# Quantised network, pass 2: blocks of neighbouring groups, six rotating output banks, and a part of the last adds on GpSimd

## Chip, cores and metric

One NeuronCore of a Trainium2 chip runs the kernel. The metric is the device time of one execution in microseconds (us), and the median of several executions is compared. The engines are TensorE (PE in the profile, its weight loads PEld), VectorE (DVE), ScalarE (ACT), GpSimd (POOL) and SyncE (SP), whose queue starts most transfers.

## What is computed

Two layers, each x = x + ffn(cond(x)), on x of 16 x 256 tokens with 256 features. The change concerns only the last step, a two-layer network on quantised activations and weights:

```python
def quant_act_uint8(x):
    s = max(max(x), EPS) / 255
    return clip(round(x / s), 0, 255) * s, s

def quant_linear(x, w, b):
    xq, s_in = quant_act_uint8(x)
    wq, s_w = quant_weight_int8_perchannel(w)
    bq = round(b / (s_in * s_w)) * (s_in * s_w)
    return einsum('btd,fd->btf', xq, wq) + bq

h = relu(quant_linear(y, w1, b1))        # 256 -> 1024
x = x + quant_linear(h, w2, b2)          # 1024 -> 256
```

The scale of the second quantisation needs the largest value of h over all tokens, so that h has to be complete once before any of it can be quantised.

## The kernel before

The 4096 tokens are eight groups of 512. The 1024 hidden features are eight chunks f of 128 (FC = 8). The quantised network comes last in the kernel, in `ffn_pe`, `ffn_act`, `ffn_dve` and `ffn_pool`, one program for each engine; the order on each engine is written out, and semaphores join them.

Pass 1 finds the largest h. A unit (n, f) is the product of w1's chunk f with the two groups 2n and 2n + 1: 128 features by 1024 tokens, in two PSUM banks; three pairs of banks take turns. `SUM_UNITS` is the order of the 32 units. VectorE reduces each to its maximum per feature (L1542). A unit with `is_held(n)`, which is n odd (groups 2, 3, 6 and 7), is first copied by ScalarE into SBUF (L1478): VectorE reduces the copy, the bank is free after the copy, and pass 2 can use the copy again. Between the units ScalarE also quantises four of the groups (L1465) and copies transposed groups (L1458).

After the maximum is known, pass 2 goes through five blocks, each with all eight chunks: three of two groups and two of one group.

```python
BLOCKS = ((0, 2), (1, 3), (4, 6), (5,), (7,))
OUT_BANK = (4, 4, 4, 4, 6)
```

For a chunk, TensorE recomputes the sums of the group that was not kept (`hidden`, L1426, 512 columns into one of four rotating banks, four units ahead). ScalarE applies scale, bias and ReLU, group by group, from the bank or from the kept copy, 512 columns each, and writes float16 (L1496). VectorE rounds and clips the chunk in place (its own `hidden`, L1560). TensorE adds the chunk's eight products with w2 into the block's output banks (`output`, L1438), four halves of two tiles each, banks 4 to 7.

When a block's last chunk is in, VectorE, during the next block, multiplies each half by its scale out of PSUM (`scaled`, L1575) and adds to it (`added`, L1587): for groups 0 to 3 the second bias, for groups 4 to 7 x with the bias already in it (`x_with_bias`, L1592). At the start of a block VectorE does the two scalings ahead of the quantising of the same step. Groups 0 to 3 leave by a transfer of GpSimd's queue that accumulates into the output (L1659); the halves of groups 4 to 7 leave by SP's queue, in order (L2141).

Of the kernel before, what the change touches and what calls it, by code (L numbers as in the profile page):

```python
# [17 lines left out]
P = 128  # L18
# [115 lines left out]
BLOCKS = ((0, 2), (1, 3), (4, 6), (5,), (7,))  # L134
HELD_SUMS = {2: (0, 0), 3: (0, 1), 6: (1, 0), 7: (1, 1)}
HIDDEN = [(i, f) for i in range(len(BLOCKS)) if BLOCKS[i][0] not in HELD_SUMS for f in range(FC)]
OUT_BANK = (4, 4, 4, 4, 6)
# [14 lines left out]
def is_held(n):  # L152

    return n % 2 == 1
# [8 lines left out]
def held_upto(u):  # L163

    return sum(is_held(n) for n, f in SUM_UNITS[:u])

def written_upto(i, f):

    return sum(FC * len(b) for b in BLOCKS[:i]) + f * len(BLOCKS[i])


def halves_upto(i):

    return sum(2 * len(b) for b in BLOCKS[:i])

# [19 lines left out]
def build_program(nc, zT, xn, h0T, WT, b_row, alphaT, gate_wT, gate_b, w1T, b1T, w2T, b2, rwT, rtwT, rbias,  # L197
                  sw1T, sw3T, sw2T, rw1T, rw2T, fw1n, fb1T, fw2n, fb2, const, pads_d, rows_d, results_d, mrows_d, mresults_d, rweights_d, out):
    ctx = ExitStack()
    with ctx:  # L200
# [18 lines left out]
        def carve(a):  # L219
# [3 lines left out]
            def part(n, dt=F32):  # L223
# [46 lines left out]
                for a in (xsn_flat, work[:, 3072:3072 + GROUPS // 2 * GT * MROW])]  # L270
# [50 lines left out]
                  for a in (xsn_flat[:, 0:2 * GT * D], xsn_flat[:, 2 * GT * D:4 * GT * D], stage_flat, wq_words, hid_words)]  # L321
        hid1_words = hid1.rearrange("p s c n -> p (s c n)").bitcast(F32)
        held_sums = [[work[:, 1024 * f:1024 * (f + 1)] for f in range(FC)],
                     [a[:, 1024 * n:1024 * (n + 1)] for a, count in ((stage_flat, 2), (hid1_words, 2), (xsn_flat, 4))
                      for n in range(count)]]
# [200 lines left out]
        ob = sem("ob")  # L526

# [830 lines left out]
        def ffn_pe(pe):  # L1358
# [17 lines left out]
            def sums(u):  # L1376
# [3 lines left out]
                if u >= 3:  # L1380
                    if is_held(SUM_UNITS[u - 3][0]):
                        pe.wait_ge(ia_held, held_upto(u - 2))
                    else:
                        pe.wait_ge(ia_mx, u - 2)
# [27 lines left out]
            hidden_users = {b: ("sums", len(SUM_UNITS) - 1 + b // 2) for b in range(4)}  # L1412
            out_users = {}
            at = {"halves": 0}

            def hidden(h):

                if h >= len(HIDDEN):
                    return
                b, (i, f) = h % 4, HIDDEN[h]  # L1420
                kind, n = hidden_users[b]
                pe.wait_ge(ia_mx if kind == "sums" else hb_h, n)
                hidden_users[b] = ("block", written_upto(i, f) + 1)
                g = BLOCKS[i][0]
                for k in range(DC):
                    last = pe.matmul(ps[:, b], w1qT[:, k, f * P:(f + 1) * P],  # L1426
                                     yqT[:, k, GN * g:GN * (g + 1)], start=(k == 0), stop=(k == DC - 1))
                last.then_inc(hb_ps, 1)

            def output(i, f):  # L1430

                first, halves = OUT_BANK[i], 2 * len(BLOCKS[i])
                pe.wait_ge(hb_qd, FC * i + f + 1)
                for h in range(halves):
                    if f == 0 and first + h in out_users:
                        pe.wait_ge(ob_s, out_users[first + h])
                    for q in (2 * h, 2 * h + 1):
                        last = pe.matmul(ps[:, first + h, (q % 2) * D:(q % 2 + 1) * D],  # L1438
                                         V[i % 2][:, f, q * P:(q + 1) * P], w2qT[:, f], start=(f == 0 and q % 2 == 0),
                                         stop=(f == FC - 1), skip_group_check=True)  # L1440
                    if f == FC - 1:
                        last.then_inc(ob_ps, 1)
                        at["halves"] += 1
                        out_users[first + h] = at["halves"]

            for h in range(4):
                hidden(h)
            largest(1)
            for i in range(len(BLOCKS)):
                for f in range(FC):  # L1450
                    hidden(FC * i + f + 4)
                    output(i, f)

        def ffn_act(act):
# [18 lines left out]
            for u, (n, f) in enumerate(SUM_UNITS):  # L1473
                if u in QUANTISED_AT:
                    quantised(QUANTISED_AT[u])
                if is_held(n):
                    act.wait_ge(ia_ps, u + 1)
                    act.activation(held_sums[n // 2][f], banks(u), ACT.Copy).then_inc(ia_held, 1)  # L1478
# [4 lines left out]
            units = 0  # L1483
            for i in range(len(BLOCKS)):
                for f in range(FC):
                    for m, g in enumerate(BLOCKS[i]):
                        if g in HELD_SUMS:
                            n, half = HELD_SUMS[g]
                            src = held_sums[n][f][:, GN * half:GN * half + GN]
                        else:  # L1490
                            src = ps[:, units % 4]
                            units += 1
                            act.wait_ge(hb_ps, units)
                        if i >= 2 and f == 0 and m == 0:
                            act.wait_ge(ob_ps, halves_upto(i - 1))
                        act.activation(V16[i % 2][:, f, m * GN:(m + 1) * GN], src, ACT.Relu, scale=sc1[:, f:f + 1],  # L1496
                                       bias=fb1[:, f:f + 1]).then_inc(hb_h, 1)
# [8 lines left out]
        def ffn_dve(dve):  # L1506
# [28 lines left out]
            for u, (n, f) in enumerate(SUM_UNITS):  # L1535
                if is_held(n):
                    dve.wait_ge(ia_held, held_upto(u + 1))
                    src = held_sums[n // 2][f]
# [18 lines left out]
            def hidden(i, f):  # L1557
                n = len(BLOCKS[i]) * GN
                dve.wait_ge(hb_h, written_upto(i, f) + len(BLOCKS[i]))
# [901 lines left out]
```

## Time and profile before

| | us |
|---|---|
| median of three runs | 1105.56 (1105.12 to 1106.73) |
| span of the profiled execution | 1104.6 |
| median above that span | 0.96 |
| pass 1 begins, first reduction | 1008.0 |
| pass 2 begins, first activation | 1049.65 |

The profiled execution's own time is its span, from the first to the last instruction; what the runs show beyond it lies outside that span. Moments in the text, such as 1049.65, are microseconds from the start of the span.

### The profile page before, as it was taken

Reading aid. Unit: us, or ns where it says so; the run is one execution under the profiler, and the core shown is the slowest. Engines: PE = TensorE matmul, PEld = TensorE weight load, DVE = VectorE, ACT = ScalarE, POOL = GpSimd, SP = SyncE. Lnnn points to the kernel's source line nnn. Section 1 sums busy time; section 2 is a strip of 40 time slices with the busy share of each in tenths; the row PEclk is TensorE's granted clock in tenths of the full one; section 3 lists DMA queues with packets and bytes.
Section 4 is the critical chain, followed back from the end, with each engine's and each line's share of the span. In section 5 each row is a group of like instructions: output and inputs, shape, how many; then the busy total and the mean of one; then the engine's idle time right before and its main releaser. Section 6 shows DMA issues by size and latency. Waiting matters only on the chain.

```text
span 1104.6 us, 29578 instructions
## 1 busy us (share of the span) xinstructions
PE 954.1 (86%) x9653; PEld 751.4 (68%) x9663; DVE 771.6 (70%) x2791; ACT 541.7 (49%) x1764; POOL 371.9 (34%) x412
## 2 busy tenths in 40 slices
PE   6777777777777699999999999996789999897787
PEld 5566665666656588888888888886455666574354
DVE  5676767767677676889655566654673688778977
ACT  4555555555555433333334334334643656536496
POOL 1001121211212346743334233332477767721000
PEclk9999999999999999999999999998899999998999
DMA  8322332323223445954643443544635778682024
GB/s 233 107 83 75 98 99 79 116 78 100 94 78 116 106 84 105 209 104 93 147 69 57 63 67 59 66 70 95 211 106 185 184 179 205 157 297 94 1 39 115
DMA packets 136267, 124.91 MB, mean 113 GB/s; under 512 B 80162, under 2 KB 115747, under 8 KB 135939
## 3 DMA queue, kind: packets, MB, share of 16 engines
q1 hardware_dynamic: 115010, 83.36, 29.2%
q0 software_dynamic: 21120, 39.77, 16.0%
q8 instruction: 80, 1.31, 0.5%
q14 instruction: 57, 0.46, 0.1%
HBM read 62.88 MB, written 56.87 MB: 108 GB/s over the span
## 4 chain that ended last, share of the span: by engine, by line
PE 62%; DVE 17%; ACT 11%; issue 6%; DMA 3%; POOL 1%; SPq 0%; DVEq 0%; ACTq 0%; POOLq 0%
PE ps L1706 17%; PE ps L1716 16%; PE ps L2349 8%; PE ps L833 8%; DVE ps L2276 6%; PE ps L2354 5%; ACT work L2200 4%; ACT ps L2195 4%; DVE imax L1542 3%; PE ps L1438 2%; PE ps L2319 2%; PE ps L2327 1%; DMA mresults<-lane,mdest 1%; PE ps L1426 1%; POOL mresults L1642 1%
## 5 line engine op out<-in xcount | busy, mean ns | idle before, releaser
L1735 ACT ACTIVATE lane<-ps,b_now 128x256 f32<-128x256 f32 (+1 forms) x312 | 140.7, 454 | 239.8 <-PE ps L1706 225.2
L1706 PE MATMUL ps<-lane,W 128*128 128x256 f16 (+1 forms) x1872 | 198.3, 265 | 1.6 <-issue 1.0
L1716 PE MATMUL ps<-W,lane 128*128 x1704 | 192.7, 273 | 0.5 <-DVE lane L1814 0.5
L1706 PEld LDWEIGHTS ps<-lane,W 128*128 x1872 | 171.1, 98 | 24.8 <-issue 4.2
L1716 PEld LDWEIGHTS ps<-W,lane 128*128 128x128 f16 x1704 | 165.6, 98 | 21.5 <-issue 1.2
L1896 POOL DMA_INDIRECT results<-lane,dest x71 | 113.8, 1603 | 193.3 <-DVE lane L1800 137.1
L2349 PE MATMUL ps<-work 128*128 128x16 f16 x2048 | 98.9, 177 | 86.1 <-ACT work L2200 85.4
L2349 PEld LDWEIGHTS ps<-work 128*128 128x128 f16 x2048 | 76.3, 107 | 137.8 <-ACT work L2200 136.4
L1814 DVE TENSOR_TENSOR lane<-lane 128x256 f16<-128x256 f32 (+1 forms) x312 | 125.6, 403 | 10.8
L1866 POOL DMA_INDIRECT rows<-work,slot_of x64 | 63.4, 990 | 156.4 <-DVE ps L2276 152.5
L1812 DVE CAST lane<-lane 128x256 f16<-128x256 f32 (+1 forms) x312 | 91.4, 293 | 20.4 <-ACT lane L1735 20.1
L2292 DVE TENSOR_TENSOR work<-ps,work 128x32 f16<-128x32 f32 x256 | 48.9, 191 | 78.3 <-ACT ps L2202 78.1
L2319 PE MATMUL ps<-work 128*128 128x128 f32 x256 | 98.3, 490 | 5.7 <-DVE work L2240 4.9
L2276 DVE TENSOR_TENSOR_SCAN ps<-ps,work 128x64 f32<-128x64 f32 x256 | 76.4, 298 | 31.2 <-ACT ps L2195 8.2
L2259 DVE SCALAR_TENSOR_TENSOR work<-ps,alpha,work 128x16 f32<-128x16 f32 x510 | 93.2, 224 | 0.0
L833 PE MATMUL ps<-W,work 128*128 128x512 f16 x384 | 92.2, 388 | 0.9 <-DVE W L1229 0.7
L2195 ACT ACTIVATE ps<-ps 128x32 f32<-128x32 f32 x256 | 46.6, 182 | 94.4 <-PE ps L2354 94.4
L1800 DVE SCALAR_TENSOR_TENSOR lane<-ps,b_now 128x512 f32<-128x512 f32 (+1 forms) x39 | 25.1, 643 | 89.7 <-PE ps L1716 89.7
L2200 ACT ACTIVATE work<-ps 128x32 f16<-128x32 f32 x256 | 50.5, 197 | 75.1 <-DVE ps L2276 71.5
L1642 POOL DMA_INDIRECT mresults<-lane,mdest x71 | 70.6, 995 | 28.7 <-issue 17.4
L2190 ACT ACTIVATE W<-stage 128x128 f16<-128x128 f32 x256 | 78.7, 308 | 0.0
L2300 DVE SCALAR_TENSOR_TENSOR W<-stage,W 128x128 f16<-128x128 f32 x256 | 71.4, 279 | 0.0
(299 smaller groups left out, 1549.9 us busy)
## 6 DMA issues: line engine op xcount, KB each, us to landing
stage<-in_w1T SPq DMA_DIRECT2D x16, 512.0 KB, 3.9
stage<-in_w2T SPq DMA_DIRECT2D x16, 512.0 KB, 4.1
b_now<-in_b SPq DMA_DIRECT2D x39, 128.0 KB, 3.1
W<-mrows SPq DMA_DIRECT2D x16, 260.0 KB
work<-in_zT SPq DMA_DIRECT2D x32, 128.0 KB, 2.3
results<-in_xn SPq DMA_DIRECT2D x32, 128.0 KB
W<-results SPq DMA_DIRECT2D x16, 256.0 KB, 3.8
W<-mresults SPq DMA_DIRECT2D x4, 1024.0 KB, 8.7
```

Of the source, the lines that this page charges most:

```text
L833: last = pe.matmul(dst, lhs(a, k), rhs(b, k), start=(n == 0 and k == ks[0]), stop=(n == 2 and k == ks[-1]))
L1706: last = pe.matmul(ps[:, f % 4, 0:wide], of_e(W1[:, bass.ds(e, 1), a, k, f * P:(f + 1) * P]), xrows[:, b, k], start=(i == 0 and k == 0), s ...
L1716: last = pe.matmul(ps[:, 4 + q, 0:D], hid[:, a, f, q * P:(q + 1) * P], of_e(W2[:, bass.ds(e, 1), b, f]), start=(i == 0 and f == 0), stop=( ...
L1735: act.activation(v4[:, f % 4, 0:wide], ps[:, f % 4, 0:wide], ACT.Relu, bias=b1_now[:, p, f:f + 1], scale=A_SCALE / W_SCALE).then_inc(l1_v, 1)
L1812: dve.tensor_copy(hi, v).then_inc(split0, 1)
L1814: dve.tensor_tensor(lo, v, hi, ALU.subtract).then_inc(l1_hid, 1)
L1896: pool.indirect_dma_start(out=results_d, in_=obuf[:, p, q], in_offset=None, compute_op=ALU.add, out_offset=bass.IndirectOffsetOnAxis(ap=de ...
L2200: act.activation(hring[:, j % 2, 0, :, c:c + BATCH], u[:, :, :, 1], ACT.Tanh, scale=0.5)\
L2259: dve.scalar_tensor_tensor(zs[:, j % 2, c // BATCH, k, :, 1], h[:, k], alpha[:, k:k + 1], z[:, j, k, c:c + BATCH], ALU.mult, ALU.add).then ...
L2276: dve.tensor_tensor_scan(ps[:, 5, 0:2 * DB], ps[:, 6, 0:2 * DB], zs[:, j % 2, s % STEPS_PER_TILE].rearrange("p c b v -> p (c b v)"), 0.0, ...
L2319: pe.matmul(dst, wz[:, k, cols], z[:, slot, k, :], start=(k == 0), stop=False, skip_group_check=True)
L2349: pe.matmul(ps[:, b + m, c:c + BATCH], w[:, k, m * P:(m + 1) * P], hring[:, prev, 0, k, pc:pc + BATCH], start=False, stop=False, skip_grou ...
```

## The change

The blocks are now four pairs of neighbouring groups. Which units are kept changes to a checkerboard of n and f, so that in every block four chunks are kept for both groups and four have to be recomputed for both; `chunk_at` orders the chunks of a block so that a kept one and a recomputed one alternate. ScalarE's activation now takes a whole chunk of 1024 columns in one instruction. The recomputed chunk has one pair of banks (0 and 1). The outputs have six (2 to 7), which the halves use in rotation. In each step of a block the outputs of the first group are followed by the outputs of the second group for the chunk before. VectorE quantises ahead of the scalings. Of the last eight halves, GpSimd adds x with the bias to the first six (`pool_adds`); SP waits for GpSimd or VectorE accordingly.

```diff
-BLOCKS = ((0, 2), (1, 3), (4, 6), (5,), (7,))
-OUT_BANK = (4, 4, 4, 4, 6)
+BLOCKS = ((0, 1), (2, 3), (4, 5), (6, 7))
+HALVES = 4
+OUT_BANKS = 6
+def out_bank(i, h):
+    return 2 + (HALVES * i + h) % OUT_BANKS
...
-def is_held(n):
-    return n % 2 == 1
+def is_held(n, f):
+    return (n + f) % 2 == 0
+def chunk_at(i, j):
+    return j ^ (i % 2)
+MADE_AGAIN = [(i, chunk_at(i, j)) for i in range(len(BLOCKS)) for j in range(1, FC, 2)]
...
+def pool_adds(i, h):
+    return HALVES * (i - 2) + h + 1 if i == 2 or (i == 3 and h < 2) else 0
...
+            def made_again(c):
+                if c:
+                    i, j = divmod(2 * c - 1, FC)
+                    pe.wait_ge(hb_h, FC * i + j + 1)
+                else:
+                    pe.wait_ge(ia_mx, len(SUM_UNITS) - 1)
+                i, f = MADE_AGAIN[c]
+                for m, g in enumerate(BLOCKS[i]):
+                    for k in range(DC):
+                        last = pe.matmul(ps[:, m], w1qT[:, k, f * P:(f + 1) * P],
+                                         yqT[:, k, GN * g:GN * (g + 1)], start=(k == 0), stop=(k == DC - 1))
...
+            def output(i, j, m):
+                f = chunk_at(i, j)
+                pe.wait_ge(hb_qd, FC * i + j + 1)
+                for h in (2 * m, 2 * m + 1):
+                    if j == 0 and HALVES * i + h >= OUT_BANKS:
+                        pe.wait_ge(ob_s, HALVES * i + h - OUT_BANKS + 1)
...
-            for h in range(4):
-                hidden(h)
+            made_again(0)
             largest(1)
             for i in range(len(BLOCKS)):
-                for f in range(FC):
-                    hidden(FC * i + f + 4)
-                    output(i, f)
+                for j in range(FC):
+                    c = FC // 2 * i + j // 2 + 1
+                    if j % 2 and c < len(MADE_AGAIN):
+                        made_again(c)
+                    output(i, j, 0)
+                    if j:
+                        output(i, j - 1, 1)
+                output(i, FC - 1, 1)
...
+                    if is_held(i, f):
+                        src = held_sum(i, f)
+                    else:
+                        src = ps[:, 0:2].rearrange("p b n -> p (b n)")
+                        act.wait_ge(hb_ps, FC // 2 * i + j // 2 + 1)
+                    if i >= 2 and j == 0:
+                        act.wait_ge(ob_ps, halves_upto(i - 1))
+                    act.activation(V16[i % 2][:, f], src, ACT.Relu, scale=sc1[:, f:f + 1], bias=fb1[:, f:f + 1])\
+                       .then_inc(hb_h, 1)
...
+                for j in range(FC):
+                    hidden(i, j)
+                    if j < 2:
+                        scaled(i - 1, 2 * j)
+                        scaled(i - 1, 2 * j + 1)
+                    elif j < 6 and not pool_adds(i - 1, j - 2):
+                        added(i - 1, j - 2)
+                    elif i < 3 and j == 6:
+                        x_with_bias(ADDED + 1 + i)
+            for h in range(HALVES):
                 scaled(len(BLOCKS) - 1, h)
+                if not pool_adds(len(BLOCKS) - 1, h):
+                    added(len(BLOCKS) - 1, h)
...
+            for i in (2, 3):
+                for h in range(HALVES):
+                    if pool_adds(i, h):
+                        g, q = BLOCKS[i][h // 2], 2 * (h % 2)
+                        th = late_out[:, g - ADDED, q:q + 2]
+                        pool.wait_ge(ob_s, halves_upto(i) + h + 1)
+                        pool.wait_ge(xb_ready, g - ADDED + 1)
+                        pool.tensor_tensor(th, th, x1[:, GT * g + q:GT * g + q + 2], ALU.add).then_inc(ob_pool, 1)
             pool.wait_ge(out_done, 16 * ADDED)
```

## Rows read from the trace of the kernel before

**Rows 1.** Busy time (and instructions) of each engine in stretches, then granted clock, DMA.

```profile
1007.50:1047.00 39.50, 33.02 (x175) 15.04 (x175) 36.70 (x33) 25.00 (x26) 4.16 (x4) 0.97 0.00 0
...
1051.60:1062.40 10.80, 10.65 (x71) 7.72 (x74) 7.94 (x14) 10.80 (x17) 0.00 (x0) 0.87 0.01 2
...
1086.00:1099.60 13.60, 10.69 (x79) 6.88 (x77) 10.92 (x29) 9.45 (x13) 0.00 (x0) 1.00 0.38 130
```

**Rows 2.** Order of time, ScalarE, pass 2: start, length, line; the idle time before.

```profile
1049.65 0.78 ACT L1496 ACTIVATE W<-ps,fb,sc 128x512 f16<-128x512 f32 x1 [7.29 <-DVE fb L1555]
...
1060.60 0.79 ACT L1496 ACTIVATE W<-ps,fb,sc 128x512 f16<-128x512 f32 x1
...
1071.53 0.82 ACT L1496 ACTIVATE W<-ps,fb,sc 128x512 f16<-128x512 f32 x1
...
1082.47 1.61 ACT L1496 ACTIVATE W<-ps,fb,sc 128x512 f16<-128x512 f32 x2
```

**Rows 3.** The chain that ended last, one step of a wide block.

```profile
1056.59 0.43 PE ps L1426 x2
1057.02 0.87 PE ps L1438 x8
```

**Rows 4.** Order of time, TensorE: a block border, and the narrow blocks.

```profile
1064.25 0.99 PE L1438 MATMUL ps<-lane,W 128*128 128x256 bf16 x6 [0.70 <-DVE W L1560]
1065.44 0.39 PE L1438 MATMUL ps<-lane,W 128*128 128x256 bf16 x2 [0.20 <-DVE W L1575]
...
1095.14 0.61 PE L1438 MATMUL ps<-lane,W 128*128 128x256 bf16 x4 [1.36 <-DVE W L1560]
```

**Rows 5.** Order of time, all engines, the last 8 us.

```profile
1096.75 2.79 PE L1438 MATMUL ps<-lane,W 128*128 128x256 bf16 x24 [0.19 <-DVE W L1560]
1099.36 0.69 DVE L1575 TENSOR_TENSOR work<-ps,W 128x512 f32<-128x512 f32 x1 [1.59 <-PE ps L1438]
1100.09 0.69 DVE L1587 TENSOR_TENSOR work<-work,W 128x512 f32<-128x512 f32 x1
1100.70 0.68 DVE L1575 TENSOR_TENSOR work<-ps,W 128x512 f32<-128x512 f32 x1
1101.41 0.69 DVE L1587 TENSOR_TENSOR work<-work,W 128x512 f32<-128x512 f32 x1
```

**Rows 6.** Order of time, VectorE, pass 1: the fourth reduction and the last three.

```profile
1013.79 1.22 DVE L1542 TENSOR_REDUCE imax<-work 128x1 f32<-128x1024 f32 x1 [0.92 <-ACT work L1478]
...
1043.53 3.48 DVE L1542 TENSOR_REDUCE imax<-ps 128x1 f32<-128x1024 f32 x3
```

**Rows 7.** Order of time, ScalarE, pass 1: its first copy of kept sums.

```profile
1012.74 1.01 ACT L1478 ACTIVATE work<-ps 128x1024 f32<-128x1024 f32 x1
```

**Rows 8.** Instruction groups by form, ScalarE: count, busy us, mean ns of one.

```profile
L1496 ACT ACTIVATE W<-ps,fb,sc 128x512 f16<-128x512 f32 x32 | 25.6, 801 | 10.3 <-DVE fb L1555 7.3 <-PE ps L1426 3.0
...
L1469 ACT ACTIVATE W<-W,round,inv 128x1024 f16<-128x1024 f32 x1 | 1.2, 1242 | 4.5 <-DVE inv L1516 4.5
```

**Rows 9.** Instruction groups by form, VectorE, pass 2.

```profile
L1560 DVE TENSOR_SCALAR W<-W 128x1024 bf16<-128x1024 f16 x24 | 10.1, 420 | 4.3 <-ACT W L1496 4.1
...
L1592 DVE TENSOR_TENSOR W<-W 128x1024 f32<-128x1024 f32 x4 | 4.9, 1218 | 0.0
...
L1600 DVE RECIPROCAL W<-W 128x256 f32<-128x256 f32 x1 | 1.7, 1745 | 0.0
```

**Rows 10.** Busy time and granted clock around the start of pass 2.

```profile
1048.40:1050.50 2.10, 0.02 (x1) 0.02 (x2) 1.07 (x5) 0.85 (x2) 0.00 (x0) 1.00 0.00 0
...
1051.00:1054.00 3.00, 2.50 (x11) 1.50 (x11) 2.08 (x4) 3.00 (x6) 0.00 (x0) 0.50 0.00 0
```

**Rows 11.** Instruction groups by form, GpSimd, the whole span.

```profile
L1654 POOL CAST W<-lane 128x1024 bf16<-128x1024 uint8 x4 | 4.2, 1040 | 26.4 <-ACT lane L1465 26.4
L1650 POOL TENSOR_SCALAR W<-ident,sw 128x128 f32<-128x128 f32 x2 | 3.9, 1939 | 13.6 <-DVE W L1214 13.6
```

More of the change, by code:

```diff
@@ L526, in build_program @@
         ob = sem("ob")
+        ob_pool = sem("ob_pool")
         count = {"v": 0}
@@ L1410, in ffn_pe @@
                     transposes(TRANSPOSES_AT[u])
[L1412 to L1427, printed above, removed]
-                last.then_inc(hb_ps, 1)
@@ L1441, in output @@
-                    if f == FC - 1:
+                        last = pe.matmul(ps[:, out_bank(i, h), (q % 2) * D:(q % 2 + 1) * D],
+                                         V[i % 2][:, f, q * P:(q + 1) * P], w2qT[:, f], start=(j == 0 and q % 2 == 0),
+                                         stop=(j == FC - 1), skip_group_check=True)
+                    if j == FC - 1:
                         last.then_inc(ob_ps, 1)
-                        at["halves"] += 1
-                        out_users[first + h] = at["halves"]
@@ L1475, in ffn_act @@
                     quantised(QUANTISED_AT[u])
-                if is_held(n):
+                if is_held(n, f):
                     act.wait_ge(ia_ps, u + 1)
-                    act.activation(held_sums[n // 2][f], banks(u), ACT.Copy).then_inc(ia_held, 1)
+                    act.activation(held_sum(n, f), banks(u), ACT.Copy).then_inc(ia_held, 1)
                 if u in TRANSPOSES_AT:
@@ L1481, in ffn_act @@
             act.wait_ge(bq_ready, 2)
-            units = 0
             for i in range(len(BLOCKS)):
[L1485 to L1497, printed above, removed]
+                for j in range(FC):
+                    f = chunk_at(i, j)
+                    if is_held(i, f):
[7 more added lines that the diff above has]
+                       .then_inc(hb_h, 1)
         def round_bias(dve, b, scale, r):
@@ L1610, in ffn_dve @@
             for i in range(1, len(BLOCKS)):
[L1611 to L1618 removed]
+                for j in range(FC):
+                    hidden(i, j)
[5 more added lines that the diff above has]
+                    elif i < 3 and j == 6:
                         x_with_bias(ADDED + 1 + i)
[L1620 to L1621 removed]
+            for h in range(HALVES):
                 scaled(len(BLOCKS) - 1, h)
[L1623 removed]
+                if not pool_adds(len(BLOCKS) - 1, h):
+                    added(len(BLOCKS) - 1, h)
         def mixture_pool(pool):
```

59 lines of the change are left out of this document (20 added, 39 removed).

## The prediction

> **What bounds the kernel now.** I first read the busy time of each engine in stretches of the quantised network [rows 1]. In pass 1 (1007.5 to 1047.0) VectorE is busy for 36.7 of 39.5 us. In the first blocks of pass 2 ScalarE never rests (10.80 of 10.80 us), TensorE is close behind it, VectorE has a quarter free. In the last stretch, the two blocks of one group, no engine is full: TensorE works 10.7 of 13.6 us.
>
> Then the order of time on ScalarE [rows 2]: the activation that opens a block starts at 1049.65, 1060.60, 1071.53 and 1082.47. The three wide blocks therefore take 10.94 us each, 16 activations at a pitch of 0.684 us, with no gap: 1.37 us for a chunk of 1024 columns. The chain that ended last gives TensorE's price for the same chunk [rows 3]: two recomputed products 0.43 us and eight output products 0.87 us, 1.30 us. So ScalarE, not TensorE, sets the pace of the wide blocks, by 0.07 us a chunk; on top TensorE stops at block borders, 0.70 and 0.20 us, for VectorE's quantising and scaling [rows 4], and 1.36 us once in the narrow blocks.
>
> If TensorE ran pass 2 without a stop, it would need 32 chunks x 0.87 us of outputs and 64 recomputed products x 0.215 us, 41.6 us. It takes from 1049.65 to the end of its last run at 1099.54 [rows 5], 49.9 us. About 8 us is there to be won at most.
>
> **The change part by part.**
>
> *Work that stays.* The recomputed products are again 64 (four chunks of eight, two groups, two halves of the contraction, four blocks), the output products 256, the kept sums 16, the sums reduced 32.
>
> *Pass 1.* The kept sums are now units 0, 2, 5, 6, 9, 10, ... in place of 3, 5, 7, ... VectorE's reductions run at 1.14 us (26 of them from 1013.79 to 1043.53) [rows 6], and were fed late only at the start: the fourth began at 1013.79, when ScalarE's first copy, begun at 1012.74, was done [rows 7]. ScalarE reaches that place only behind transposes and quantising that do not move. Now unit 2 needs this copy, so that the *third* reduction begins at 1013.79 and 30 are left instead of 29. I followed the new order from there: a pair of kept units is followed by a pair that is not, each copy ends before its reduction is due, and three bank pairs are enough to keep VectorE fed. The cost is one reduction, 1.14 us, less the little idle time that VectorE had later; I take 1.0, bounds 0 (units 0 and 1 fill the gap another way) and 1.14. The waits behind the last reduction keep their length, so ScalarE opens pass 2 at 1049.65 + 1.0 = 1050.65.
>
> *ScalarE, 32 activations of 1024 columns in place of 64 of 512.* The form is in the trace once, with a scale and a bias per partition and 1024 columns: 1.24 us; the 512-column form takes 0.80 [rows 8]. The latter's pitch is 0.684, so consecutive ones overlap by 0.12 and the wide one will have a pitch of about 1.12 us a chunk (bounds 1.0, the copy's time [rows 7], and 1.37, no gain). At 1.12 it is under TensorE's 1.30: TensorE becomes the bound, and any ScalarE pitch up to 1.30 costs the same.
>
> *The single pair of recompute banks.* The next recompute waits for the activation that reads the pair. The ring recompute 0.87, activation 1.24, two hand-overs, is some 2.2 us for two chunks, against TensorE's 2.60 for the same two. It does not bind; from an activation of 1.6 us on it would.
>
> *Six output banks, and VectorE quantising ahead of scaling.* A block's first two halves find banks released long before. Its second two need the first two halves of the previous block scaled, and the order on TensorE puts them one chunk later. VectorE's two scalings take 1.2 us there, about what this order leaves. The border stops (0.9 us) should all but vanish: I take 0.1 at each of three borders, bounds 0 and 0.9. x plus bias, 1.22 us at a time, moves within a block where VectorE has slack; the reciprocal of 1.75 us [rows 9] delays one quantising in block 0, under the slow clock below.
>
> *The slow start.* The granted clock is 0.50 (1.2 GHz, the lower level) from about 1051 to 1054, after TensorE had worked 0.02 of the 2.1 us before 1050.5 [rows 10]. The new start has the same hole and a slightly longer one, as it recomputes one chunk ahead instead of four units. I take some 3.2 us at half speed again, 1.6 us lost, bounds 0 and 3.2 (a second such stretch).
>
> *TensorE's end.* First output product: 1050.65 + 1.24 + 0.42 of VectorE + 0.1 = 1052.4. Then 32 x 0.87 + 15 recomputes x 0.87 = 40.9 us, 1.6 for the clock, 0.3 for borders: 1095.2.
>
> *GpSimd's six adds.* The trace has no add of two 512-column inputs on GpSimd. The nearest row is its cast of 1024 columns, 1.04 us, which reads as many columns as the add's two inputs; the far row is a 128-column multiply at 1.94 us while VectorE was adding, four times which is 7.8 us [rows 11]. Lower bound 0.53, half the cast. Few of VectorE's instructions in block 3 are adds, so I stay near the cast and take 1.3. The Trainium skill (GPSIMD Engine Reference, Elementwise side-by-side cycle accounting) gives 4.50 us for an add of 2048 columns; a quarter is 1.12 us, an estimate, and the sum would be as with 1.3. No run so far shows it. Four adds, 5.2 us, fit into block 3; ahead of them in GpSimd's queue stand only the accumulating transfers of blocks 0 and 1, due before. What they may hold up is VectorE's quantising of block 3: I take 0.4 us, bounds 0 and 2.8 (rival 2). TensorE's end: 1095.6.
>
> *The tail.* Before: TensorE's end 1099.54, two scalings and two adds to 1102.10, transfer to 1104.6 [rows 5]: 5.06 us. Now the last block has four halves. Halves 0 and 1 end 1.1 and 0.9 us before TensorE does; VectorE scales them until 0.15 us after it, then scale, add, scale, add at the old pitches (0.73, 0.61) ends 2.9 us after it, and the last transfer adds 2.5: 5.4. GpSimd's two adds end at about 2.2, in time for SP's queue, which sends the halves in order. Since they run beside VectorE's two adds I take 5.8, bounds 5.1 and 6.8. Span: 1095.6 + 5.8 = 1101.4, 3.2 less than the profiled 1104.6. The median of the runs shown is 0.96 above that span, so 1105.56 - 3.2 = 1102.4.
>
> **The rivals.**
>
> 1. *The saved time is lost at the start and the borders.* The low clock comes twice (1.6 more) and the borders keep half their stops (1.1 more): 1105.1, no change. For it: the hole before the first output is as long as the one that preceded the slow stretch [rows 10]. Against: banks and order no longer force the stops [rows 4].
>
> 2. *GpSimd's adds hold VectorE.* If a VectorE instruction cannot run beside a GpSimd add, each of four adds delays one quantising by up to 1.3 us; about 0.6 us of that is TensorE's lead, so 4 x 0.7 = 2.8 us, and the two in the tail delay VectorE's last adds by 1.0 more than taken: 1102.4 + 2.4 + 1.0 = 1105.8, no change. For it: GpSimd's multiply beside VectorE's adds took 1.94 us for an eighth of the columns that its cast took 1.04 for [rows 11], so the two engines do meet. Against: the waiter there was GpSimd. The Trainium skill (SBUF — State Buffer, Who interferes with whom) says that an instruction of VectorE with two inputs in SBUF, or in a two-port mode, and one of GpSimd exclude each other for the whole instruction, whichever came first. By that rule, the quantising that comes second would wait; the slow multiply agrees with the rule, and no row yet shows VectorE waiting.
>
> 3. *GpSimd becomes the bound: slower.* The place is the end of its queue: the second add of block 3 is its sixth, and the last two halves' transfers stand behind it on SP. The first add can start at about 1085.1, so the end is 1085.1 + 6p + 2.5. The saving is gone at p = 2.8 us, and it is slower by over 0.2% from p = 3.2; at 7.8 the median would be near 1135. For it: the multiply's row. Against: VectorE's adds, beside which that was measured, are just what these blocks no longer have, but for two.
>
> **How the numbers follow.** The forecast (TensorE bound, tail 0.3 to 1.7 us longer) has 0.66, at 1102.4, and its own range is 1100.6 to 1103.3; rival 1 has 0.12, rival 2 0.14, rival 3 0.08. Two tenths of a per cent, 2.2 us, is about what a measurement of this kernel can tell from no change: faster is under 1103.35, slower above 1107.8. That makes 0.66 faster, 0.26 same, 0.08 slower. With no loss in pass 1 and no slow clock the time would be near 1099.8; rivals 1 and 2 in full stand at 1105.1 and 1105.8. The range from 1100.5 to 1105.5 leaves out rival 3 and the ends of the others.
>
> **What would show it.** Pass 1's last reduction ending near 1048 instead of 1047.0; wide activations of 1.24 us with gaps, waiting for TensorE; TensorE's two-chunk period at 2.6 us across borders without waits for the scaling line; TensorE's last product near 1095.5; GpSimd's adds at 1.0 to 1.6 us; the span's end 5.4 to 6.8 us behind TensorE's. Wrong it would be if activations stayed back to back (ScalarE still the bound), if the low clock reached past 1056, or if quantisings of block 3 began only as GpSimd adds ended.

## The result, and the profile after

The changed kernel takes 1112.2 us (median of 5 runs, 1110.14 to 1113.08) against 1105.56 us for the kernel before beside it (5 runs, 1104.73 to 1107.9). The ratio is 1.0049, with a 95% interval of 1.0034 to 1.0064: slower, where 1102.4 was forecast. The profiled execution, the longest of the five (1113.08 us), has a span of 1110.9 us where the sum gave 1101.4, so 9.5 us have to be found.

Begin at the end of the span. TensorE's last products, in order of time on that engine:

```profile
1085.06 1.03 PE L1441 MATMUL ps<-W,lane 128*128 128x512 bf16 x4
...
1087.67 1.03 PE L1441 MATMUL ps<-W,lane 128*128 128x512 bf16 x4
1088.73 1.05 PE L1453 MATMUL ps<-lane,W 128*128 128x256 bf16 x8
...
1091.37 1.05 PE L1453 MATMUL ps<-lane,W 128*128 128x256 bf16 x8 [1.59 <-DVE W L1574]
...
1095.72 3.41 PE L1453 MATMUL ps<-lane,W 128*128 128x256 bf16 x28
```

TensorE is done at 1099.13; the sum had 1095.6 there. What follows is in the instructions of the line that closes the program (kind, count, duration in ns, start in us):

```profile
L213 POOLq DRAIN  x1: 11061/11061/11061, 1099.6 to 1099.6; - x1
...
L213 SPq DRAIN  x1: 7/7/7, 1105.4 to 1105.4; - x1
...
L213 POOLq EVENT_SEMAPHORE  x2: 17/17/17, 1110.7 to 1110.8; - x2
```

SP has seen the last transfer land at 1105.4 and is through its closing drain in 7 ns. GpSimd's closing drain lasts until 1110.7, and only then do the engines meet. So the span does not end with the last transfer, as the prediction had it, but 5.3 us later, with an engine that shows no work. Now the order of time on GpSimd:

```profile
1087.12 5.31 POOL L1682 TENSOR_TENSOR work<-work,W 128x512 f32<-128x512 f32 x4 [2.80 <-DVE work L1589]
1098.85 2.96 POOL L1682 TENSOR_TENSOR work<-work,W 128x512 f32<-128x512 f32 x2 [6.42 <-DVE work L1589]
```

Its last add ends at 1101.8, and the drain ends 8.9 us behind it. The same line of the kernel before:

```profile
L200 POOLq DRAIN  x1: 8812/8812/8812, 1088.1 to 1088.1; - x1
...
L200 SPq DRAIN  x1: 7/7/7, 1104.3 to 1104.3; - x1
```

The drain was already there, 8.8 us long, but GpSimd had nothing to do after 1088, and its drain was over at 1096.9, 7.4 us before SP's. The changed kernel gives GpSimd work almost to the last, and the drain moves out from under its cover. The chain of waits does not show it, since a drain counts as no work: the chain ends with VectorE's add at 1101.32. The waits of SP's queue do show it, under a wrong name:

```profile
SPq L213 <- PEq L213: 5.4, 1, 5.4
```

SP waits 5.4 us at the end; the view names TensorE's queue, which had long been done. A wait for several engines is put down to one of them, and here the drains above say which one it was.

The other 4 us come earlier. ScalarE in pass 2, in order of time, where [rows 2] had the pitch of the kernel before:

```profile
1052.44 1.24 ACT L1510 ACTIVATE W<-work,fb,sc 128x1024 f16<-128x1024 f32 x1 [5.60 <-DVE fb L1569]
...
1062.33 1.20 ACT L1510 ACTIVATE W<-ps,fb,sc 128x1024 f16<-128x1024 f32 x1 [0.28 <-PE ps L1441]
...
1064.93 1.20 ACT L1510 ACTIVATE W<-ps,fb,sc 128x1024 f16<-128x1024 f32 x1 [0.28 <-PE ps L1441]
```

The mechanism of the change works: the activations take 1.20 to 1.24 us, ScalarE waits 0.28 us for TensorE, and two chunks take 2.60 us (1064.93 - 1062.33). But pass 2 opens at 1052.44, not at 1050.65, and TensorE needs 44.93 us from its first output product at 1054.20 to its end, not 43.2. Of the first delay, 0.64 us is older than pass 1: the reduction to one maximum ahead of it (L1523, L1509 in the kernel before) begins at 1001.02 instead of 1000.38. VectorE's rows in block 3, and its last add, bear on the second:

```profile
1086.34 1.29 DVE L1589 TENSOR_TENSOR work<-ps,W 128x512 f32<-128x512 f32 x2
1087.55 1.13 DVE L1574 TENSOR_SCALAR W<-W 128x1024 bf16<-128x1024 f16 x1
1088.60 1.27 DVE L1589 TENSOR_TENSOR work<-ps,W 128x512 f32<-128x512 f32 x2
1089.80 3.25 DVE L1574 TENSOR_SCALAR W<-W 128x1024 bf16<-128x1024 f16 x3
...
1101.32 1.04 DVE L1601 TENSOR_TENSOR work<-work,W 128x512 f32<-128x512 f32 x1
```

Beside GpSimd's four adds (1087.12 to 1092.43) one quantising takes 1.13 us and three together 3.25 us, in place of 0.42 each [rows 9]; TensorE stops 1.59 us for the one at 1089.80. The scalings among them, which read PSUM, are not longer (1.29 and 1.27 us for two). VectorE's last add, beside GpSimd's, takes 1.04 instead of 0.69 [rows 5].

Three suspects, then: GpSimd's drain, GpSimd's adds holding VectorE, and pass 1. For pass 1, VectorE's reductions in order of time; the kernel before has two waits for a copy there, 0.92 [rows 6] and 0.21 us, and two for TensorE, 2.7 us in all:

```profile
1009.39 1.22 DVE L1556 TENSOR_REDUCE imax<-work 128x1 f32<-128x1024 f32 x1 [1.54 <-ACT work L1495]
...
1013.63 1.22 DVE L1556 TENSOR_REDUCE imax<-work 128x1 f32<-128x1024 f32 x1 [1.89 <-ACT work L1495]
...
1018.99 1.22 DVE L1556 TENSOR_REDUCE imax<-work 128x1 f32<-128x1024 f32 x1 [0.76 <-ACT work L1495]
...
1023.38 2.34 DVE L1556 TENSOR_REDUCE imax<-work 128x1 f32<-128x1024 f32 x2 [0.90 <-ACT work L1495]
...
1048.28 1.21 DVE L1556 TENSOR_REDUCE imax<-ps 128x1 f32<-128x1024 f32 x1
```

VectorE waits four times for a copy of ScalarE's, 5.1 us in all. The first wait is for unit 0, which is now kept too. The windows of the profile (busy time and instructions of TensorE, its weight loads, VectorE, ScalarE, GpSimd; granted clock) say what happened between the second and the third of these:

```profile
1014.70:1016.00 1.30, 0.00 (x0) 0.00 (x0) 1.30 (x3) 1.27 (x2) 1.04 (x1) 1.00 0.00 0
1016.00:1019.60 3.60, 3.56 (x15) 1.88 (x16) 2.85 (x3) 2.45 (x3) 1.04 (x1) 0.53 0.00 0
```

TensorE stood still for 1.35 us, waiting for VectorE to read a pair of banks, and then worked at the lower level, 1.2 GHz, for most of the next 3.6 us (mean granted clock 0.53):

```profile
1016.04 1.86 PE L1408 MATMUL ps<-W,lane 128*128 128x512 bf16 x4 [1.35 <-DVE imax L1556]
```

### The profile page after: what moved, and what is told of

It reads as the page before. It is cut to its first block, busy times and chain, and to the rows that moved or that the text cites. A ratio compares the mean times of both kernels' runs of the same rounds, so it can differ in the third digit from the quotient of the medians.

```text
span 1110.9 us, 29545 instructions
## 1 busy us (share of the span) xinstructions
PE 956.9 (86%) x9662; PEld 753.1 (68%) x9663; DVE 772.8 (70%) x2777; ACT 534.2 (48%) x1732; POOL 375.0 (34%) x418
## 4 chain that ended last, share of the span: by engine, by line
PE 64%; DVE 17%; ACT 11%; issue 5%; DMA 2%; SPq 0%; POOL 0%; DVEq 0%; ACTq 0%; POOLq 0%
PE ps L1728 17%; PE ps L1738 16%; PE ps L852 9%; PE ps L2374 8%; DVE ps L2301 6%; PE ps L2379 5%; ACT work L2225 4%; ACT ps L2220 4%; DVE imax L1556 3%; PE ps L1453 2%; PE ps L2344 2%; PE ps L2352 1%; PE ps L1441 1%; DVE W L1355 1%; DMA results<-lane,dest 1%
```

## The experiments

The theory after these rows: the drain costs what lies behind the last transfer, and comes from when GpSimd finishes, not from what the adds do elsewhere; the adds in block 3 cost some 1.5 us through VectorE; the order of pass 1 costs some 2 us when the clock falls. Against it: that the drain's length belongs to the adds and their waits, so that work on GpSimd would be free of it elsewhere; that the adds of block 2 and not the drain cost the time; and that pass 1's loss lies in which sums are kept and not in their order. Kernels measured together share their runs of the kernel before: medians 1106.19, 1105.52, 1105.64 and 1105.69 us, in four groups of 18 to 29 runs.

**All eight adds on VectorE (e1).**

```diff
+POOL_ADDS = ()
 def pool_adds(i, h):
-    return HALVES * (i - 2) + h + 1 if i == 2 or (i == 3 and h < 2) else 0
+    return POOL_ADDS.index((i, h)) + 1 if (i, h) in POOL_ADDS else 0
...
-                        sp.wait_ge(ob, halves_upto(2) + h - 1)
+                        sp.wait_ge(ob, halves_upto(i) + h + 1 - sum(p < (i, h) for p in POOL_ADDS))
```

> The changed kernel with all sixteen adds on VectorE, none on GpSimd. Theory A (the end of the span is GpSimd's closing drain, 8.9 us behind its last add, and its adds hold up VectorE's quantising in block 3): the drain starts when the accumulating transfers are in, near 1088, and is hidden; TensorE ends 1.8 us earlier, near 1097.3; VectorE's tail has four scalings and four adds, to 4.3 us behind TensorE, and the last transfer 2.5: span near 1104, 7 us less than the changed kernel, level with the kernel before. Rival B (the 5.4 us behind the last transfer belong to the new program's end and not to GpSimd's adds): span near 1109.5.

1105.62 us (1102.73 to 1110.18, 12 runs), ratio 0.9998 (0.9985 to 1.0010): 6.6 us less than the changed kernel, and no gain. Its profiled execution, the shortest of the twelve, has a span of 1100.9 us, beside the 1101.4 of the forecast; it came to the maximum ahead of pass 1 at 999.48, 0.9 us earlier than the profile of before, so the agreement is partly luck. In order of time on TensorE, its first output product and its last run:

```profile
1050.36 1.04 PE L1456 MATMUL ps<-lane,W 128*128 128x256 bf16 x4 [3.04 <-DVE W L1577]
...
1090.67 3.40 PE L1456 MATMUL ps<-lane,W 128*128 128x256 bf16 x28
```

That is 43.7 us from first to last, 1.2 less than with the adds on GpSimd. The stages as a whole understate the hold, because the low clock covers more of this one (to 1054.5, 4.1 us) than of the changed kernel's (to 1057.1, 2.9 us). Into block 3, from the start of one recompute of TensorE to the start of the next, it is 2.76 us here (1084.43 to 1087.19) and 4.58 in the changed kernel (1087.67 to 1092.25): the hold costs 1.8 us. GpSimd's drain, 8.8 us as ever, ends at 1094.58, and SP's at 1100.63 closes the span. The quantisings of block 3, as a group by form of VectorE in the changed kernel and in e1 (count, busy us, mean ns):

```profile
L1574 DVE TENSOR_SCALAR W<-W 128x1024 bf16<-128x1024 f16 x9 | 6.5, 741 | 4.0 <-ACT W L1510 4.0
```

```profile
L1577 DVE TENSOR_SCALAR W<-W 128x1024 bf16<-128x1024 f16 x9 | 3.8, 424 | 2.5 <-ACT W L1513 2.4
```

No quantising is long without the adds. Pass 1 here is the same program as in the changed kernel, and TensorE makes the same stop, but the clock does not fall:

```profile
1013.00:1014.20 1.20, 0.04 (x1) 0.05 (x2) 1.20 (x2) 1.20 (x2) 0.85 (x1) 1.00 0.00 0
1014.20:1018.00 3.80, 3.80 (x30) 2.23 (x31) 3.80 (x4) 2.79 (x4) 1.04 (x1) 1.00 0.00 0
```

In this execution pass 1, first reduction to last, takes 38.0 us, 1.0 less than in the kernel before (39.0); in the profiled execution of the changed kernel it takes 40.1. So the order does not cost 2 us always: it costs them in executions in which the clock falls behind that hole, two of the six profiles with this program of pass 1 (the changed kernel and e2, not e1, e3, e6 and e11). The mean granted clock of the twelve executions goes with their times: 1102.73 to 1103.97 us at 0.984 or 0.985, 1103.80 to 1106.10 at 0.982, 1106.21 to 1107.47 at 0.981, 1109.51 and 1110.18 at 0.977. From 0.985 to 0.981 is 0.004 x 1105 = 4.4 us of full clock, an estimate, and about the step in time.

That mean is over the whole execution, though, and the clock also differs in stages that the change leaves alone: from 785 to 870 us the mean granted clock is 0.98 in the profile of before, 0.94 in that of the changed kernel and 0.90 in that of e8, and the maximum ahead of pass 1 comes at anything from 999.48 (e1) to 1004.42 (e8). So the spread of the times is not shown to come from pass 1 alone. (One execution, at 1105.14, is recorded at 0.815; so are some of most kernels, the one before among them, at ordinary times. The profile of e12 is one of these: from 12 to 380 us its recorded clock is 0.50, and yet TensorE is busy there for 280.47 us, against 280.44 in the profile of before with 1.00. There the reading did not go with a slower TensorE, and I leave such executions out of the comparison.)

**The adds of block 2 alone on GpSimd (e2)**, with `POOL_ADDS = ((2, 0), (2, 1), (2, 2), (2, 3))` in the same edit.

> GpSimd adds the four halves of the third block only, VectorE the last four. Theory A: GpSimd's adds end near 1092.4, the drain near 1101.3, hidden; block 3 still has its long quantisings and TensorE's stop of 1.6 us, TensorE ends near 1099; the end is VectorE's tail and the last transfer, near 1106. Rival B: near 1111. Rival C (the long quantisings of block 3 are not GpSimd's doing): the same TensorE end here as in the kernel without GpSimd adds.

1106.22 us (1103.45 to 1107.76, 11 runs), ratio 0.9997 (0.9987 to 1.0008). GpSimd's drain ends at 1100.95, under cover of SP's:

```profile
L216 POOLq DRAIN  x1: 11181/11181/11181, 1089.8 to 1089.8; - x1
...
L216 SPq DRAIN  x1: 7/7/7, 1105.4 to 1105.4; - x1
```

VectorE in order of time, in block 3:

```profile
1087.23 1.13 DVE L1577 TENSOR_SCALAR W<-W 128x1024 bf16<-128x1024 f16 x1
...
1089.48 3.25 DVE L1577 TENSOR_SCALAR W<-W 128x1024 bf16<-128x1024 f16 x3
```

The long quantisings are back, TensorE needs 45.0 us from first to last instead of 43.7, and the time is the median of e1 plus 0.6, with intervals that overlap. The hold is real: into block 3, one recompute to the next takes 4.58 us again, 1.8 more than in e1; four adds in block 3 are nevertheless not what made the kernel slower.

**The last two adds alone on GpSimd (e3)**, with `POOL_ADDS = ((3, 0), (3, 1))`.

> GpSimd adds only the two halves of the last block. Theory A: block 3 is free of the long quantisings, TensorE ends near 1097.3, the two adds near 1100, and the drain behind them ends the span near 1109. Rival B also gives about 1109 to 1110, but with the end not tied to GpSimd's drain; rival C: TensorE ends near 1099.

1109.88 us (1108.32 to 1110.86, 5 runs), ratio 1.0033 (1.0020 to 1.0046). TensorE's 43.35 us are the shortest so far, and the kernel is slower all the same:

```profile
L216 POOLq DRAIN  x1: 11062/11062/11062, 1095.1 to 1095.1; - x1
...
L216 SPq DRAIN  x1: 7/7/7, 1101.0 to 1101.0; - x1
```

GpSimd's drain ends at 1106.2, 5.2 us behind SP's. Between e2 and e3 the loss goes with *when* GpSimd works last, not with how many adds it makes.

**The kernel before, with GpSimd waiting to the end (e4).** No work is added; GpSimd only waits for the last half to be added before it closes.

```diff
             pool.wait_ge(out_done, 16 * ADDED)
+            pool.wait_ge(ob, halves_upto(len(BLOCKS)))
```

> The kernel before, where GpSimd, after its accumulating transfers, waits in addition for VectorE's last add (1102.1) and does nothing else. Theory A1 (the closing drain takes about 8.8 us from the moment that GpSimd reaches it): the drain runs from 1102.2 to 1111 and the span grows by 6.4 us to 1111. Rival A2 (the drain's length is what GpSimd's own last work, adds or transfers, still needs): the drain is short, the span stays at 1104.6.

1113.08 us (1110.7 to 1115.54, 6 runs), ratio 1.0058 (1.0043 to 1.0072):

```profile
L200 POOLq DRAIN  x1: 8812/8812/8812, 1104.7 to 1104.7; - x1
...
L200 SPq DRAIN  x1: 7/7/7, 1106.6 to 1106.6; - x1
```

One wait makes the kernel before as slow as the changed one. (This execution came to pass 1 2.6 us later than the profile of before, and to TensorE's end 2.3 us later; the drain ends 6.9 us behind SP's.) So the 8.8 us do not belong to GpSimd's adds: that rival falls. They follow GpSimd's last instruction, whatever it is.

**Is the price paid at each drain, or once (e6)?** The edit of e3, and a drain by hand ahead of the two adds, while GpSimd is idle.

```diff
+            pool.wait_ge(out_done, 16 * ADDED)
+            pool.drain()
             for i in (2, 3):
...
-            pool.wait_ge(out_done, 16 * ADDED)
```

> The kernel with GpSimd's two adds in the last block, where GpSimd waits for its accumulating transfers and executes a drain of its own ahead of the two adds. Theory A1 (a drain costs 8.8 us whenever one stands behind GpSimd's work): an early one of 8.8 us near 1086 to 1095 and a closing one of 8.8 us behind the adds, span near 1106 as without it. Rival A3 (the 8.8 us are paid once, for the transfers that GpSimd has started since the program began): the early drain takes 8.8 us, the closing one well under 1 us behind the last add, and the span ends with the last transfer, near 1101.

1105.23 us (1103.44 to 1107.20, 12 runs), ratio 0.9996 (0.9984 to 1.0008), 4.6 us less than e3. The two drains of GpSimd, each by its line, and its two adds:

```profile
L1679 POOLq DRAIN  x1: 8812/8812/8812, 1085.8 to 1085.8; - x1
```

```profile
L216 POOLq DRAIN  x1: 2938/2938/2938, 1094.9 to 1094.9; - x1
```

```profile
1094.82 2.94 POOL L1687 TENSOR_TENSOR work<-work,W 128x512 f32<-128x512 f32 x2 [13.46 <-DVE work L1592]
```

The first drain takes the 8812 ns; the closing one ends at 1097.82, 0.07 us behind the last add. The price is paid once. But the adds also bring nothing: from TensorE's end to SP's closing drain it is 7.0 us, against 6.56 in e1, where VectorE made all of them.

**Which half of the sums is kept (e7).** e1, with the other parity kept and the order of the units as it is.

```diff
-    return (n + f) % 2 == 0
+    return (n + f) % 2 == 1
...
-    return j ^ (i % 2)
+    return j ^ (1 - i % 2)
```

> The changed kernel with all adds on VectorE and the unit order unchanged, but the other half of the units kept: the first unit is not kept, pairs of kept and of other units follow each other as before. If the kept first unit alone made VectorE wait (theory F), pass 1 is as good here as with units in turn; if the pairs do (theory D), VectorE waits 1 us and more near the fourth and the eighth unit and slow stretches in pass 1 come back in some executions.

1106.65 us (1104.29 to 1111.01, 12 runs), ratio 1.0005 (0.9990 to 1.0019). VectorE still waits for copies early in pass 1, in order of time:

```profile
1012.01 1.22 DVE L1559 TENSOR_REDUCE imax<-work 128x1 f32<-128x1024 f32 x1 [1.39 <-ACT work L1498]
...
1016.82 1.22 DVE L1559 TENSOR_REDUCE imax<-work 128x1 f32<-128x1024 f32 x1 [0.73 <-ACT work L1498]
```

Pass 1 takes 39.6 us, and the executions spread as far as those of e1, at mean clocks from 0.984 down to 0.979 for the longest (one recorded at 0.816 aside). Choosing the other half is no cure.

**The units in turn (e5).** As e7, but with the units in plain order, so that kept and not kept alternate.

```diff
-    order = [(0, 0), (0, 1)]
...
+    return [(n, f) for n in range(GROUPS // 2) for f in range(FC)]
```

> The changed kernel with all adds on VectorE, and in pass 1 the units one pair of groups after the other, kept and not kept in turn, the first not kept (the chunks of pass 2 alternate accordingly). Theory D (in the changed order two kept units and then two that are not follow each other; VectorE waits for the copies, TensorE for VectorE, and in some executions TensorE's clock then falls to 1.2 GHz for some 3.5 us in pass 1, which costs 2.1 us): here TensorE's stop near the sixth unit and the second slow stretch are gone in every execution, pass 1 takes 38 us or less from its first reduction, and the span is near 1101 without the second group of times near 1105. Rival E (the spread of pass 1 does not come from the order of the units): the same two groups of times as with the changed order.

1104.88 us (1103.61 to 1106.80, 12 runs), ratio 0.9988 (0.9976 to 1.0000). The profiled pass 1 is no shorter (38.8 us, where 38 or less was expected: a miss), but no execution lies above 1106.8, and the mean clock never below 0.982. Against e7, which differs by the order alone, that is 1.8 us of the median; the intervals of the two ratios overlap a little, and 8 of the 29 executions of the kernel before beside them lie above 1106.8 without the changed order. That the order of the units shortens the longest executions is therefore likely, not shown. At the start of pass 2 the clock is still low:

```profile
1052.50:1057.30 4.80, 4.71 (x19) 2.75 (x20) 3.77 (x8) 3.72 (x4) 0.00 (x0) 0.50 0.00 0
```

**Filling the hole ahead of pass 2 (e8).** The kernel of e5, and 13 products that nothing reads, into a free bank, where TensorE waits for pass 1's last maximum; the outputs are computed as before.

```diff
+            def busy(count, bank):
+                for n in range(count):
+                    pe.matmul(ps[:, bank], w1qT[:, 0, 0:P], yqT[:, 0, 0:GN], start=True, stop=True)
...
+            busy(13, 4)
```

> The kernel with units in turn and all adds on VectorE; TensorE fills its hole ahead of pass 2 with 13 products of 512 columns whose results nobody reads. Theory G (the stretch at 1.2 GHz at the start of pass 2 follows TensorE's 3 us hole there and costs 1.5 us or more): the granted clock stays at 1.00 through the start, from the first output product to TensorE's last it takes 42.3 us instead of 44.2, and the median falls by about 1.7 us, to near 1103. Rival H (the slow stretch is covered by the reciprocal on VectorE and the start of the activations): the clock stays up and the time stays, near 1104.9.

1104.24 us (1101.78 to 1107.43, 9 runs), ratio 0.9975 (0.9964 to 0.9986). The clock at the start of pass 2:

```profile
1055.90:1058.50 2.60, 2.47 (x15) 1.40 (x16) 2.13 (x3) 2.60 (x3) 0.00 (x0) 1.00 0.00 0
```

TensorE needs 42.83 us from first output to end instead of 44.18, which is 1.35 us; the sum on record had 1.6 for this stretch. The ratio's interval overlaps that of e5, so the times alone do not tell the two apart. (The profiled execution, the longest of the nine at 1107.43, came into pass 1 4 us later than the profile of before.)

**Filling the hole ahead of pass 1 too (e9)**, with `busy(8, 0)` behind the first maximum.

> As the run with the hole ahead of pass 2 filled, and 8 such products in TensorE's hole ahead of pass 1 as well. Theory G: transposes and the first two units run at 2.4 GHz, the first reduction begins about 0.5 us and the third about 1 us earlier against the maximum of the first quantisation; near 1102. Rival H: ScalarE's quantising and copies set the start of pass 1, no gain on the run with one hole filled.

1103.16 us (1101.17 to 1106.13, 10 runs), ratio 0.9980 (0.9968 to 0.9992): not told apart from the last. In its profile the clock was at 0.50 from 1001.2 to 1004.4 nonetheless, and again from 1045.5 to 1048.8. The products that nothing reads were slower for it: they kept TensorE until its first output product, which came 2.54 us behind the first activation instead of 1.76, so that the filling itself cost some 0.8 us.

**The same filling in the kernel before (e12)**, 8 products and 9.

```diff
+            busy(8, 0)
...
+            busy(9, 5)
```

> The kernel before, with TensorE's holes ahead of pass 1 (8 products) and ahead of pass 2 (9 products) filled. If the gain of the runs with filled holes belongs to the holes alone, this kernel gains the same 1.7 to 3 us on the kernel before, near 1103. If it belongs to blocks in which TensorE is the bound, there is less to gain here, since ScalarE sets the pace of the first three blocks: under 1 us, near 1105.

1105.23 us (1103.43 to 1107.79, 12 runs), ratio 0.9999 (0.9987 to 1.0010). The filling by itself gains nothing, although the mean clocks of its executions, 0.985 to 0.991, lie above those of the kernel before beside it, 0.980 to 0.989. That fits a kernel in which ScalarE sets the pace and a quicker TensorE waits for it.

**The changed kernel, with one drain (e11).** Nothing else is touched; the drain stands ahead of the accumulating transfers, when GpSimd waits for x anyway.

```diff
+            pool.drain()
             pool.wait_ge(x_out, 16 * ADDED)
```

> The changed kernel as it is, with one more line: GpSimd executes a drain after pass 1's casts, where it then idles for 50 us, ahead of its four accumulating transfers. If the 8.8 us are paid once for the transfers started so far, the early drain takes 8.8 us and the closing one, behind the last add, stays short: the span falls by 5.4 us to the last transfer's end, near 1105.5, and the median to about 1107, level with the kernel before or little above it. If the four transfers that are started afterwards call for the full time again, the closing drain takes 8.8 us behind the last add and the span stays near 1110.

1107.09 us (1105.43 to 1111.02, 12 runs), ratio 1.0013 (1.0000 to 1.0025). That is 5.1 us less than the changed kernel, from one line:

```profile
L1669 POOLq DRAIN  x1: 9576/9576/9576, 1017.6 to 1017.6; - x1
```

```profile
L213 POOLq DRAIN  x1: 2629/2629/2629, 1099.3 to 1099.3; - x1
...
L213 SPq DRAIN  x1: 7/7/7, 1105.1 to 1105.1; - x1
```

The long drain lies in idle time of pass 1, and the closing one ends at 1101.9, 0.4 us behind the last add (1101.5) and before SP's, although four accumulating transfers came in between. The quantisings of block 3 are as long as ever (1.13 to 1.52 us): the 1.5 us that still lie between this median and that of e1 are near the hold's price of 1.8.

**The best of the parts together (e10).** Units in turn, both holes filled, the drain by hand, and one add, the first half's of block 3, on GpSimd.

```diff
+POOL_ADDS = ((3, 0),)
...
+            pool.wait_ge(out_done, 16 * ADDED)
+            pool.drain()
```

> As the run with both holes filled, and GpSimd executes its drain after its accumulating transfers and then adds one half of the last block only. Theory A3 (the drain's 8.8 us are paid once, and before the end): the closing drain is short, VectorE's tail has one add less, 0.6 us less than with both holes filled. Rival: GpSimd's add holds up VectorE's add beside it and the transfers, as it does with two, and the tail is no shorter.

1101.94 us (1099.94 to 1104.53, 6 runs), ratio 0.9958 (0.9943 to 0.9974): faster than both kernels, by 0.42% than the one before. VectorE's and GpSimd's adds that meet, in order of time:

```profile
1095.58 1.03 DVE L1605 TENSOR_TENSOR work<-work,W 128x512 f32<-128x512 f32 x1
```

```profile
1094.55 1.52 POOL L1688 TENSOR_TENSOR work<-work,W 128x512 f32<-128x512 f32 x1 [13.56 <-DVE work L1593]
```

The one add takes 0.2 us off the tail (6.36 us from TensorE's end to SP's drain against 6.56), where 0.6 was expected: a miss. The intervals do not tell this kernel from e9.

## Why the prediction was wrong

**The tail: the step that failed.** The sum took 5.8 us from TensorE's end to the span's end, bounds 5.1 and 6.8, by following the last half through VectorE, GpSimd and SP's queue. It asked when GpSimd's two adds end (at about 2.2 us behind TensorE, measured 2.7) and whether SP's transfers wait for them; it did not ask what GpSimd still has to do when its work is over. The measured tail is 11.8 us: 6.3 to SP's closing drain, where the 5.8 stood for the whole tail, and 5.5 more for GpSimd's closing drain and the engines' meeting. (The 0.5 in the first part goes with both engines' adds, which were longer beside each other.) The drain of 8.8 us was in the trace of the kernel before, hidden with 7.4 us to spare. The prediction costed each moved instruction and left out that moving work to the end of an engine's program moves that engine's end with it. That this is the cause is shown from three sides: e4 makes the kernel before slower by a wait alone, e6 takes e3's loss away, and e11 takes 5.1 us from the changed kernel with one drain. Of the 9.8 us between 1102.4 and 1112.2 some 5 are this step.

The Trainium skill (VectorE: DVE Perf Modes, The DRAIN you can't avoid) counts a constant of some 12 ns for the drains of a program's preamble and postamble, on all five engines. SP's closing drain of 7 ns is of that size; GpSimd's of 8812 ns is not, and for it the measurement decides. No run shows whether it is one of the drains that the page counts.

**Pass 1: mis-sized.** The term was +1.0, bounds 0 and 1.14, for the third reduction's wait, on the claim that three bank pairs then keep VectorE fed. It said that from there on each copy ends before its reduction is due; in the changed kernel VectorE waits for copies at 1018.99 and 1023.38 as well, and at the start already for the copy of unit 0. From the maximum ahead of pass 1 to the last reduction's end it is 46.63 us before; 46.46 to 46.60 in e1, e3, e6 and e11, whose pass 1 is that of the changed kernel; 48.48 in the changed kernel and 48.93 in e2, where the clock fell. So the term is about -0.1 without the slow stretch, at the lower bound, and +1.9 to +2.3 with it, outside. (The -0.1 flatters the change: at the start of pass 1 the clock was low until 1009.9 in the profile of before, and only until 1006.7 in that of e1.) What the working missed is TensorE's stop of 1.35 us behind a pair of units that both wait for VectorE, and what the clock may do after such a stop.

**Start of pass 2: right in size, by luck.** The clock was low from 1050.2 to 1057.1, 6.9 us instead of the 3.2 taken, and past the 1056 that the prediction named as a sign against itself. Only 2.9 us of it, from the first output product at 1054.20, fell on work that mattered, which at half speed is 1.45 us; the rest lies where TensorE waited for the first activation anyway. The first output product came 1.76 us behind the first activation's start, as predicted (1.75). e8 gives 1.35 us for a slow stretch in place of 1.6.

**ScalarE, TensorE, the banks: right.** TensorE sets the pace at 2.60 us for two chunks, activations take 1.20 to 1.24 us and wait, and a border costs 0.15 us where 0.1 was taken. The change gives what it was to give: 43.35 and 43.7 us of TensorE, first output to end, in e3 and e1, which have no GpSimd add under block 3's products, against 42.8 taken without the hold; in e5, whose clock is low to 1057.6, it is 44.18.

**GpSimd's add: right; its hold: low.** An add took 1.26 to 1.74 us, 1.40 on average, for 1.3. Its hold on VectorE was taken at 0.4 us of TensorE's time and measures 1.8 (4.58 us from recompute to recompute into block 3, against 2.76). This is the mechanism of rival 2 at two thirds of the 2.8 us that it put on TensorE; it is too small to turn the result by itself (e2: 0.9997). The Trainium skill (SBUF — State Buffer, Who interferes with whom) has an instruction of VectorE with two inputs in SBUF, or in a two-port mode, and one of GpSimd exclude each other for the whole instruction. The trace agrees in kind: a quantising of 1.13 us for 0.42, and three of 3.25 together, beside its adds, while the scalings, with one input in PSUM, keep their length.

**The rivals.** Slower was given 0.08, for GpSimd as the bound by long adds. GpSimd did become what ends the span, but not for that reason: its adds are well under the 3.2 us from which that rival decided.

**What remains.** Even without the drain and the hold, e1 gains nothing in the median, though its shortest execution is where the forecast was. Its times go with the granted clock: the sum priced one slow stretch from one profile, and the changed order of pass 1 has a hole behind which two of six profiles lose 2 us more; how much of the spread comes from there, and how much from stages that the change leaves alone, the runs do not show. With alternating units (e5) no execution took more than 1106.8 us, and filled holes bring the forecast's ratio (0.9971) with 0.9975 and 0.9980. The runs do not say what GpSimd's 8.8 us consist of.

## What to carry to other kernels

Before moving work to an engine that finishes early, read that engine's last rows to the very end, its closing drain too: early finishing may be cover for a cost that no list of busy work shows. If the price is paid once, as here, put a drain by hand into time in which the engine is idle. And behind a stop of TensorE the clock can fall in some executions and not in others, as in two of six profiles here; one profile does not price that, and the granted clock of each stage has to be read beside the times.

## What the runs showed of the hardware

- GpSimd's closing drain lasts 8812 ns in the kernel before and in e1, which end with GpSimd's wait for its transfers, and in e4, which ends with a wait for VectorE; in the changed kernel it ends 8.9 us behind GpSimd's last add. After one earlier drain of 8.8 to 9.6 us, the closing one ends 0.07 to 0.4 us behind the last add (e6, e10, e11).
- A quantising of 1024 columns takes 0.42 us alone and 1.13 to 1.51 us beside GpSimd's adds; an add of VectorE's with both inputs in SBUF 0.69 and 1.03 to 1.04.
- The same pass 1, with the same stop of 1.35 us of TensorE, went on at 2.4 GHz in one execution (e1) and mostly at 1.2 GHz for the next 3.6 us in another (the changed kernel), 38.0 us against 40.1.
- A recorded clock of 0.50 from 12 to 380 us (e12) went with 280.47 us of TensorE's work, and one of 1.00 (the kernel before) with 280.44.
